# Spreading a top-k token choice over the stages behind it: threshold bits beside local attention, places on GpSimd, lists in pieces

**Trace summary.** One profiled execution on the slowest core, in us unless ns is written; L12 is line 12 of the kernel. 1 busy time (PEld: TensorE's weight loads), 2 busy tenths in 40 slices (PEclk: granted clock), 3 DMA queues, 4 the chain that ended last, 5 costly groups with the idle time before them and its releaser, 6 DMA issues.

```text
span 2593.5 us, 35823 instructions
## 1 busy us (share of the span) xinstructions
PE 2108.3 (81%) x12326; PEld 1523.7 (59%) x12326; DVE 1451.6 (56%) x5502; ACT 916.9 (35%) x2117; POOL 305.5 (12%) x438
## 2 busy tenths in 40 slices
PE   6688599999999895995799822788999946698888
PEld 5455488988988754783455621566545425494333
DVE  2656788888888825676223266442413114348886
ACT  2233233333333312332244200234544412455776
POOL 0000100000000000230000000000003340723652
PEclk8799555555555567997699755567999977897999
DMA  2000200000000000000000100100002131352662
GB/s 96 1 6 11 48 17 17 22 17 17 22 17 16 6 29 1 2 3 1 0 1 1 65 0 1 35 1 0 1 1 100 18 55 65 84 102 46 104 102 46
DMA packets 89508, 76.13 MB, mean 29 GB/s; under 512 B 22384, under 2 KB 80624, under 8 KB 88432
## 3 DMA queue, kind: packets, MB, share of 16 engines
q1 hardware_dynamic: 81648, 65.31, 10.8%
q0 software_dynamic: 7680, 8.53, 1.7%
HBM read 48.86 MB, written 23.51 MB: 28 GB/s over the span
## 4 chain that ended last, share of the span: by engine, by line
PE 62%; DVE 13%; DMA 5%; issue 2%; SPq 2%; ACT 2%; POOL 2%; ACTq 0%; DVEq 0%; POOLq 0%
PE ps L204 58%; DMA d_pt<-big 2%; DVE big L217 2%; PE ps L208 2%; DVE sm L231 2%; DVE big L231 1%; PE ps L2128 1%; SPq L2215 1%; POOL d_acc L1890 1%; DVE sm L225 1%; DVE sm L221 1%; SPq L730 1%; DMA ke<-big 1%; DVE big L225 1%; DMA d_acc<-ke,sm 1%
## 5 line engine op out<-in xcount | busy, mean ns | idle before, releaser
L213 ACT ACTIVATE sm<-sm 128x1 f32<-128x1 f32 x512 | 174.3, 340 | 337.2 <-DVE sm L225 201.0
L204 PEld LDWEIGHTS ps<-ke,big 32*128 32x128 f32 (+2 forms) x2112 | 272.5, 252 | 19.2 <-issue 8.8
L204 PE MATMUL ps<-ke,big 32*128 32x128 f32 (+2 forms) x2112 | 278.8, 327 | 1.5 <-DVE big L225 0.9
L204 PE MATMUL ps<-big,mw 128*128 128x512 f32 (+3 forms) x476 | 240.0, 601 | 18.2 <-ACTq L252 12.9
L213 ACT ACTIVATE tmp<-ps,bi 128x512 f32<-128x512 f32 (+1 forms) x226 | 153.8, 683 | 202.1 <-PE ps L204 200.7
L213 ACT ACTIVATE big<-ps,co 128x512 f32<-128x512 f32 (+1 forms) x296 | 175.2, 646 | 61.9 <-PE ps L204 61.8
L204 PE MATMUL ps<-ke 48*128 48x256 bf16 (+4 forms) x638 | 142.8, 348 | 61.6 <-DVEq L1438 27.1
L204 PE MATMUL ps<-tmp,big 128*32 128x128 f32 (+2 forms) x1312 | 180.7, 363 | 2.5 <-DMA big<-big 2.4
L231 DVE TENSOR_REDUCE big<-ps 128x2 f32<-128x512 f32 x256 | 162.1, 674 | 24.3 <-PE ps L204 24.2
L204 PE MATMUL ps<-tmp,mw 128*128 128x512 f32 (+1 forms) x320 | 159.1, 609 | 1.3 <-ACT tmp L212 1.3
L204 PE MATMUL ps<-big,tmp 128*32 128x256 f32 (+1 forms) x1148 | 130.1, 416 | 35.6 <-DVE tmp L2383 24.9
(11 more groups left out here) (238 smaller groups left out, 4173.5 us busy)
## 6 DMA issues: line engine op xcount, KB each, us to landing
mw<-d_tab SPq DMA_DIRECT2D x32, 328.0 KB, 3.5
mw<-m SPq DMA_DIRECT2D x2, 4096.0 KB, 13.2
d_pt<-big SPq DMA_DIRECT2D x32, 192.0 KB, 5.3
ke<-d_pt SPq DMA_DIRECT2D x72, 64.0 KB
big<-d_pt SPq DMA_DIRECT2D x72, 64.0 KB
mw<-d_pt SPq DMA_DIRECT2D x48, 64.0 KB
d_xs<-big SPq DMA_DIRECT2D x5, 512.0 KB, 6.2
big<-d_xs SPq DMA_DIRECT2D x5, 512.0 KB, 6.5
```

Source lines behind the costliest of these rows:

```text
L204: return e.matmul(out, lhsT, rhs, start=start, stop=stop)
L213: return e.activation(out, in_, f, bias=K("zero")[0:out.shape[0], :] if bias is None else bias, scale=scale, **kw)
```

**Old kernel.**

| | us |
|---|---|
| three timed runs | 2578.31, 2580.2, 2595.19 |
| median | 2580.2 |
| the profiled execution, its own time | 2595.4 |
| its span, first to last instruction | 2593.5 |
| busy: TensorE / VectorE / ScalarE / GpSimd | 2108.3 / 1451.6 / 916.9 / 305.5 |
| mean granted TensorE clock | 0.742 |

**Reference program.**

```python
logits = jnp.einsum('gsd,de->gse', x, gate)
probs = jax.nn.softmax(logits, axis=-1)
flat_probs = probs.transpose(2, 0, 1).reshape(E, T)          # 8 x 4096
scores, token_idx = jax.lax.top_k(flat_probs, k=capacity)    # capacity 512
tok = flat_x[token_idx]
...                                                          # expert MLPs
routed = zeros.at[token_idx.reshape(-1)].add(scaled.reshape(E * capacity, D))
```

**Patch.** The choice stage stops after the softmax; ScalarE turns the probabilities so that partition 8b+e holds expert e's 256 probabilities of a sixteenth of the tokens (`PRT`). The tails move into this stage. The table's two stores go on SP's queue when it ends, ahead of the list's.

One threshold bit runs in each of the first 30 units of local attention: VectorE counts in one instruction (a compare with a sum along the row), TensorE sums over partitions (`BLK8`), VectorE keeps or drops the bit. At the norm's start TensorE makes the pair counts of the chosen and the equal set; GpSimd does the doubling steps and the places beside the norm. VectorE then makes digits and an eighth of the one-hot rows in each of eight units of the keys; TensorE does eight list matmuls a unit, two units later. `IDX` is written at the start of the memory stage. One barrier is gone, so later counts of `stage_end` are one lower.

```diff
 def topk_pe(e):
     logits_pe(e, W("gw2"), 8)
+    e.wait_ge(*tk_prob(1))
+    mm(e, PS[:, 1, 0:128], EYE8, EYE8).then_inc(tk_blk.sem, 1)
+    tails_pe(e)
+    e.wait_ge(*tk_prob(2))
+    for hh in range(2):
+        p = tr(e, PS[:, 2, 128 * hh:128 * hh + 128], R[0][:, 128 * hh:128 * hh + 128])
+    p.then_inc(tk_turn.sem, 1)
 def topk_act(e):
     softmax_act(e, 1, 8)
+    e.wait_ge(*tk_blk(1))
+    act(e, BLK8, PS[:, 1, 0:128], ACT.Copy).then_inc(tk_bc.sem, 1)
+    tails_act(e)
+    e.wait_ge(*tk_turn(1))
+    act(e, PRT, PS[:, 2, 0:256], ACT.Copy).then_inc(tk_tc.sem, 1)
...
+def count_pe(e, k):
+    e.wait_ge(*tk_cnt(k + 1))
+    mm(e, PS[:, 6, 0:1], BLK8, hits).then_inc(tk_tot.sem, 1)
+def count_dve(e, k):
+    e.wait_ge(*tk_thr(2 * k) if k else tk_prob(2))
+    ts(e, HIT, PRT, cand, 0.0, ALU.is_ge, AD, accum_out=hits).then_inc(tk_cnt.sem, 1)
+def keep_dve(e, dn, k):
+    e.wait_ge(*tk_tot(k + 1))
+    ts(e, won.bitcast(I32), PS[:, 6, 0:1], 512.0, None, ALU.is_ge).then_inc(dv, 1); e.wait_ge(dv, dn.up())
+    e.copy_predicated(thr, won.bitcast(I32), cand).then_inc(tk_thr.sem, 1); e.wait_ge(*tk_thr(2 * k + 1))
+    if k < 29:
+        ts(e, cand.bitcast(I32), thr.bitcast(I32), 1 << 28 - k, None, ALU.bitwise_or).then_inc(tk_thr.sem, 1)
+def spread_thr_pe(e):
+    e.wait_ge(*tk_thr(59))
+    mm(e, PS[:, 7, 0:8], thr[0:8, :].broadcast_to((8, 128)), K("ident")[0:8, 0:8]).then_inc(tk_rep.sem, 1)
+def chosen_dve(e, dn):      # thr8, then the two masks SE: is_gt and is_equal, 256 columns each
...
+def pairs_pe(e):
+    e.wait_ge(*tk_sel(2))
+    mm(e, PS[:, 6, :], K("lt"), SE)
+    mm(e, PS[:, 7, :], K("one"), SE).then_inc(tk_pair.sem, 1)
+def pairs_act(e):           # two copies of 128 x 512: LTP, ONP
...
+def places_pool(e, gn):
+    e.wait_ge(*tk_pc(2))
+    x, y, z = ONP, YA, YB
+    for sh in (1, 2, 4, 8, 16):
+        cp(e, k3(y)[:, :, 0:8 * sh], k3(x)[:, :, 0:8 * sh]).then_inc(gv, 1); gn.up()
+        tt(e, k3(y)[:, :, 8 * sh:256], k3(x)[:, :, 8 * sh:256], k3(x)[:, :, 0:256 - 8 * sh], AD).then_inc(gv, 1); e.wait_ge(gv, gn.up())
+        x, y, z = y, z, y
+    tt(e, YB, YA, ONP, SU).then_inc(gv, 1); e.wait_ge(gv, gn.up())
+    tt(e, YB, YB, LTP, AD).then_inc(gv, 1); e.wait_ge(gv, gn.up())
+    tt(e, r3(YB[:, 256:512], 8), r3(YB[:, 256:512], 8), b32(YA[:, 248:256]), AD).then_inc(gv, 1); e.wait_ge(gv, gn.up())
+    ts(e, YB, YB, 1.0, None, AD).then_inc(gv, 1); e.wait_ge(gv, gn.up())
+    tt(e, YB, YB, SE, MU).then_inc(gv, 1); e.wait_ge(gv, gn.up())
+    tt(e, PLC, YB[:, 0:256], YB[:, 256:512], AD).then_inc(gv, 1); e.wait_ge(gv, gn.up())
+    ts(e, PLC, PLC, -1.0, None, AD).then_inc(tk_pl.sem, 1)
+def digits_dve(e, dn):      # waits for tk_pl; five dependent steps of 256 columns: PHI, PLO
...
+def hot_dve(e, dn, u):      # blocks 32u to 32u+31: LO 512 columns, OH 1024, OL 512 and 4 x 128
...
+def list_pe(e, u):
+    e.wait_ge(*tk_hot(6 * u + 6))
+    for k in range(4 * u, 4 * u + 4):
+        for hh in range(2):
+            p = mm(e, PS[:, 6 + hh, 0:256], OHf[...], OLf[...], start=(k == 0), stop=(k == 31))
+    p.then_inc(tk_ps.sem, 1)
+def list_act(e):            # two copies of 128 x 256; list_dve: eight steps of 32 x 16 into IDX
...
 def win_pe(e):
     for s in range(32 + 3):
...
+        if 0 < s <= 30:
+            count_pe(e, s - 1)
+        if s == 32:
+            spread_thr_pe(e)
 def win_dve(e, dn):
     for s in range(32 + 3):
+        if s < 30:
+            count_dve(e, s)
+        if s == 33:
+            chosen_dve(e, dn)
...
+        if s < 30:
+            keep_dve(e, dn, s)
 def kn_pe(e):
...
+                if s > 1:
+                    list_pe(e, s - 2)
 def kn_dve(e, dn):
...
+                if s == 0:
+                    digits_dve(e, dn)
+                if s < 8:
+                    hot_dve(e, dn, s)
...
 # TensorE's block; ScalarE's and VectorE's likewise
     topk_pe(e)
     barrier(e, st.up())
-    listed(e)
-    tails_pe(e)
-    barrier(e, st.up())
     win_pe(e)
     barrier(e, st.up())
+    listed(e)
+    pairs_pe(e)
     ln_pe(e, LNA)
```

More of the change, by code:

```diff
@@ L217, in tt, with ts @@
             return e.tensor_tensor(out, a, b, op)
-        def ts(e, out, a, s1, s2, op0, op1=None):
+        def ts(e, out, a, s1, s2, op0, op1=None, **kw):
             if op1 is None:
                 return e.tensor_scalar(out, a, s1, None, op0)
-            return e.tensor_scalar(out, a, s1, s2, op0, op1)
+            return e.tensor_scalar(out, a, s1, s2, op0, op1, **kw)
         def stt(e, out, a, s, b, op0, op1):
@@ L1350, in program @@
         retire()
[L1351 to L1354, removed]
+        tk_prob, tk_cnt, tk_thr, tk_sel, tk_hot, tk_ix = signals("vector", 2, 30, 59, 2, 48, 8)
+        tk_turn, tk_blk, tk_tot, tk_rep, tk_pair, tk_ps = signals("tensor", 1, 1, 30, 1, 1, 8)
+        tk_tc, tk_bc, tk_pc, tk_cp = signals("scalar", 1, 1, 2, 2)
+        tk_pl, = signals("gpsimd", 1)
+        thr8, cnt8, one8, need = (small(8) for _ in range(4))
+        thr, cand, hits, won = (small(1) for _ in range(4))
+        SCN = BIG[7]
+        PRT, SE, BLK8, HIT = SCN[:, 256:512], SCN[:, 512:1024], SCN[:, 1024:1152], SCN[:, 1536:1792]
+        LTP, ONP, YA, YB = (SCN[:, 512 * i:512 * i + 512] for i in (2, 3, 4, 5))
+        PLC, PHI, PLO = SCN[:, 3072:3328], SCN[:, 3328:3584], SCN[:, 3584:3840]
+        OH = BIG[4][:, :].bitcast(BF16).rearrange("p (x n) -> p x n", n=32)
+        OL = BIG[5][:, :].bitcast(BF16).rearrange("p (x v n) -> p x v n", v=2, n=16)
+        LO = BIG[7][:, 1024:3072].bitcast(BF16).rearrange("p (x n) -> p x n", n=16)
+        OHf = OH.rearrange("p x n -> p (x n)")
+        OLf = OL.rearrange("p x v n -> p (x v n)")
+        IDX = small(32).bitcast(mybir.dt.uint32).rearrange("p (h l) -> p h l", h=2)
+        LST = [SCN[:, 512 + 256 * i:768 + 256 * i] for i in range(2)]
+        EYE8 = SCN[0:8, 1152:1280]
         def prefix_pe(e, i, m):
@@ L1403, in topk_dve @@
-            p3 = r3(lg, 8)
-            logits_dve(e, dn, 2, 8, None, lg)
+            cp(e, EYE8.rearrange("p (b e) -> p b e", e=8),
+               K("ident")[0:8, 0:8].rearrange("p (b e) -> p b e", b=1).broadcast_to((8, 16, 8))).then_inc(tk_prob.sem, 1)
+            logits_dve(e, dn, 2, 8, None, R[0])
             softmax_dve(e, dn, 1, 8)
             e.memset(thr, 0.0).then_inc(dv, 1); e.wait_ge(dv, dn.up())
[L1407 to L1413, removed]
@@ L1435, in topk_dve @@
[L1435 to L1438, removed]
+            ts(e, cand.bitcast(I32), thr.bitcast(I32), 1 << 29, None, ALU.bitwise_or).then_inc(tk_prob.sem, 1)
+        def count_pe(e, k):
[4 more added lines that the diff above has]
+            ts(e, HIT, PRT, cand, 0.0, ALU.is_ge, AD, accum_out=hits).then_inc(tk_cnt.sem, 1)
@@ new lines, in digits_dve @@
+        def digits_dve(e, dn):
+            e.wait_ge(*tk_pl(1))
+            pi = HIT.bitcast(I32)
+            cp(e, pi, PLC).then_inc(dv, 1); e.wait_ge(dv, dn.up())
+            ts(e, PLC.bitcast(I32), pi, 4, None, ALU.arith_shift_right).then_inc(dv, 1); e.wait_ge(dv, dn.up())
+            cp(e, PHI, PLC.bitcast(I32)).then_inc(dv, 1); e.wait_ge(dv, dn.up())
+            ts(e, PLC.bitcast(I32), pi, 15, None, ALU.bitwise_and).then_inc(dv, 1); e.wait_ge(dv, dn.up())
+            cp(e, PLO, PLC.bitcast(I32)).then_inc(dv, 1); e.wait_ge(dv, dn.up())
@@ new lines, in list_pe @@
+        def list_pe(e, u):
+            e.wait_ge(*tk_hot(6 * u + 6))
+            for k in range(4 * u, 4 * u + 4):
+                for hh in range(2):
+                    p = mm(e, PS[:, 6 + hh, 0:256], OHf[:, 256 * k + 128 * hh:256 * k + 128 * hh + 128],
+                           OLf[:, 256 * k:256 * k + 256], start=(k == 0), stop=(k == 31))
+            p.then_inc(tk_ps.sem, 1)
+        def list_act(e):
+            e.wait_ge(*tk_ps(8))
+            for hh in range(2):
+                act(e, LST[hh], PS[:, 6 + hh, 0:256], ACT.Copy).then_inc(tk_cp.sem, 1)
@@ L1439, in topk_dve, with list_dve @@
+        def list_dve(e):
             e.wait_ge(*tk_cp(2))
@@ L1913, in top1_pe @@
             e.wait_ge(*t1_cnt(1))
-            mm(e, PS[:, 1, 0:8], K("one"), cnt).then_inc(t1_tot.sem, 1)
-            prefix_pe(e, 3, R[0])
+            mm(e, PS[:, 1, 0:8], K("one"), cnt8).then_inc(t1_tot.sem, 1)
+            prefix_pe(e, 1, R[0])
         def top1_dve(e, dn):
@@ L2467, in _ @@
             e3_store_sp(e)
[L2468 removed]
+            e.wait_ge(stage_end, 3 * 36)
             attend_sp(e)
@@ L2591, in _ @@
             barrier(e, st.up())
-            listed(e)
-            tails_act(e)
-            barrier(e, st.up())
             win_act(e)
             barrier(e, st.up())
+            listed(e)
+            pairs_act(e)
             ln_act(e, LNA)
@@ L2671, in _ @@
             barrier(e, st.up())
+            win_dve(e, dn)
+            barrier(e, st.up())
             listed(e)
-            barrier(e, st.up())
-            win_dve(e)
-            barrier(e, st.up())
             ln_dve(e, LNA)
             barrier(e, st.up())
-            kn_dve(e)
```

(3 more changed lines are left out.)

96 lines of the change are left out of this document (39 added, 57 removed).

**Estimate beforehand.** The prediction took stages in a row with barriers as the bound. Saving 78.6 us, less 2.5 (norm) and 3 (keys), gave 73.1: profiled 2595.4 to 2522, or 2507 us against the median, range 2488 to 2537.

**After the run.** Faster: a run takes 2.7% less time than it did.

The changed kernel takes 2514.25 us (median of four runs, 2506.9 to 2521.16); beside it the kernel before took 2581.91 (2578.31 to 2595.19). The ratio is 0.9732 (95% interval 0.9688 to 0.9775). The forecast was 2507 us, range 2488 to 2537. The profiled execution took 2520.39 us (span 2518.5, mean granted clock 0.753), where 2522 was worked out.

A forecast was written before the change was run, and what follows sets the result against it.

The forecast's parts named there:

- The round: Attention: each unit with its bit goes once around four engines in series, 4.18 us; attention 132.2 us, in place of 68.8.
- The rival of overlap: Attention: the two chains overlap and TensorE bounds the unit, 2.64 us; kernel 2464 us; chance 0.08.
- Rest of the choice stage: End of the choice stage: after the softmax, copies and new transposes leave 1.8 us on the path after 1494.7.
- The norm: Norm stage: TensorE's four 512-column passes for the pair counts add 2.5 us, ends 1.7 and 3.5.
- The places: GpSimd beside the norm: 14.8 us of work, 16.5 with hand-overs, ready 16 us before VectorE wants them.
- Late, as in the rival: Keys, unit 0: GpSimd takes four times 14.8 us and VectorE stands waiting; kernel 2535 us; chance 0.08.
- What was costed at nothing: Attention: threshold's spread and masks lie under the drain (1.1 us uncovered); the table's 16 us store has 132 us.
- The keys: Keys stage: digits, one-hot work and list matmuls add 3 us; +9 at half clock, -0.5 at full clock.
- The sentence on the skill's rule: Keys: by the rule that activity releases the slow clock, they cost -0.5, not +3; the sum 3.5 us less.
- The sum: Choice stage to keys: 212.6 - 1.8 - 132.2 = 78.6 saved, less 2.5 and 3, gives 73.1 us.
- The median: Whole kernel: profiled execution lies 15.2 us above the median, so 2522 us profiled becomes a forecast of 2507 us.
- The rival of the half clock: Norm and keys: both added parts run at half clock, norm +3.5, keys +9; kernel 2514 us; chance 0.27.

The follow-up runs named there:

- the doubled count: VectorE's count done twice in each of the 30 units, against the changed kernel: attention 144.6 us in place of 132.5; whole kernel 2535.6 us.
- the count first: Count's matmul moved on TensorE's queue ahead of transposes and P·V, behind the next score, against the changed kernel: attention 87.9 us, kernel 2461.5 us, ratio to before 0.9514.

**Why the prediction was right, point by point.**

- **The round.** Right in mechanism and size: band step to P·V 1.78 (1.79 said), P·V to the next test 2.07 (1.44 and 0.63), odd unit 4.89 (4.83), even unit 3.67 (3.54), pair 8.56 (8.37), attention 132.5 (132.2). The 14 pairs are 2.7 us longer, the ends shorter by 2.4. The count took 0.41 until the band step, 0.06 over the value taken and under the upper end of 0.61: twice that is most of what the pair was off. Moving one matmul shows the cause, and the doubled count shows that a step added to the round is paid in full. One comparison misled: 4.18 a unit was called hardly less than 2.09 and 2.37, but 2.37 is the bit's old form. Against the new one alone, 1.79, the merge loses, 9.85 us in all.
- **The rival of overlap** was priced at 2.64 us a unit and 2464 us for the kernel. It is what happens with the count first (2.71 a unit, 2461.5 us); the order on the queue was the reason given against it, and it was the right one.
- **Rest of the choice stage:** 1.8 said; the stage is 18.0 in place of 15.9 (1478.82 to 1494.70), 2.1 more. That it came so near is in part luck: 0.9 of it is the 64 matmuls of the logits, the same as before, which took 12.09 in place of 11.18 at a granted clock of 0.58 against 0.63. The term itself was 1.2.
- **The norm:** 2.5 said, 2.4 measured, but by luck. With the places out of it the norm is 32.3, so the pair counts cost only 0.5: the granted clock was back at 0.50 from 1714 to 1720 before and stays at 1.00 there now. The other 1.9 came with the places, which the sum had at nothing beside VectorE: 1.5 in held steps, the rest in the last tiles, where the clock was at 0.50 for the last 5 us against 3.
- **The places:** 14.0 busy (14.8 said), from 1636.04 to 1650.9, 14.9 with hand-overs (16.5), 17.7 ahead of the digits (1668.56). Late, as in the rival, they cost 12.5 in the keys.
- **What was costed at nothing:** the threshold's spread and the masks ran from 1627.40 to 1628.83, under a drain that lasts until 1630.9; the table's store was issued at 1498.38, with 130 us of attention behind it. Neither shows on the path.
- **The keys:** the step that was mis-sized, -1.3 in place of +3. The ends were given for either clock (-0.5 and +9), and the value taken between them; the clock did rise, after two units, and VectorE's unit was 3.52, not 3.75. The sentence on the skill's rule, -0.5, was nearer than the value taken. The -0.5 doesn't follow from its own terms: six units that gain 0.6 each, 0.6 lost in unit 0 and 1.7 at the end make -1.3. That this is the measured number is luck, for the parts came out otherwise: the first two units are 1.0 longer, the next five together 4.1 shorter, the last 0.55 longer, and the end 1.25.
- **The sum:** 77 saved in the stretch, 73.1 said, 4 of it in the keys. The own time, 2520.39 against 2522, is off less, since 2 us of drift ahead of and behind the stretch came on top.
- **The median:** here the step that failed is the shift of 15.2 us from the profiled execution to the median. The profiled execution of after lies 6.1 above its median, and that is why 2514 came and not 2507.
- **The rival of the half clock** gave 2514 us, the very median measured, and was still wrong: it wanted a norm of +3.5 and keys of +9, and they came at +2.4 and -1.3. The number agrees by the shift alone.

**What to carry to other kernels.**

When two chains are interleaved on in-order queues, lay out one full round before adding up busy shares: a small result that another engine waits for belongs ahead of work that waits in turn, and its place on the queue was worth 44.6 to 51.5 us here. With it behind P·V the merge lost 10 against its two parts run apart; with it ahead the merge gained 35 to 42. Test for a round by doubling one cheap step: if the stage grows by the whole of it while the engine shows idle time, the order and not the work is the bound. Price a merge against its two parts run one after the other in their new form, not against the old form.

**What was not expected of the hardware.**

Beside GpSimd's work in the norm some of VectorE's smallest steps were held. Timeline of the norm, kernel after, both engines:

```profile
1640.20 0.17 DVE L221 TENSOR_SCALAR sm<-sm 128x4 f32<-128x4 f32 x1 [2.37 <-ACT sm L213]
...
1642.77 2.61 POOL L217 TENSOR_TENSOR big<-big 128x512 f32<-128x512 f32 x2
1642.91 1.14 DVE L221 TENSOR_SCALAR sm<-sm 128x4 f32<-128x4 f32 x1 [1.76 <-ACT sm L213]
...
1649.46 0.52 DVE L221 TENSOR_SCALAR sm<-sm 128x4 f32<-128x4 f32 x1 [1.10 <-ACT sm L213]
```

A scalar step on four columns takes 0.17; it took 1.14 when it began inside GpSimd's instruction of 512 columns, and ended at 1644.05, where the first of the two there ends (1642.77 plus 1.27, the mean of its group, is 1644.04). The step of 0.52 ended at 1649.98, where GpSimd's second addition from 1647.86 on ended (1649.95). With the places one stage later the same step in the norm stayed at 0.17 throughout, and the one in the keys took 1.09, until 1662.47, where GpSimd's 128x448 ends (1662.45). VectorE's reciprocal of the same four columns kept its 0.18 beside GpSimd, and its 128x512 steps that read PSUM their 0.66 to 0.72. The Trainium skill, SBUF — State Buffer, SBUF: two separate sides, says that the port pair which the two engines share is locked for a whole instruction, and that the other one, when its step needs the pair, waits until then: these three holds agree, to 0.03 us. One hold of 0.31 (at 1646.60) ends inside a GpSimd instruction, its scalar step from 1646.27 to 1647.78, and that is left open.

GpSimd's scalar step on 512 columns (1.51 us) took longer than its addition of two tiles of that size (1.27). VectorE's count with its sum shows 0.48 and a read of 0.08, and lets the next step start 0.41 after its own start.

The granted clock of the attention stayed at 0.50 to 0.51 (1.2 GHz) in every order of its work, with TensorE busy 62% and 97% alike, while the keys rose to 0.95. What the attention lacks for it, no run here tells.
